# Quantised x transposed as byte pairs, centred on the way out of PSUM, with the queues of four engines reordered

### What is the reference?

```python
def fake_quant(x, scale, zp):                   # scale 8/255, zp 128
    q = jnp.clip(jnp.round(x / scale + zp), 0, 255)
    return (q - zp) * scale

# x: (2, 512, 1024)   ctx_4096: (2, 1024, 1024)   weight: (1024, 1024)
x = x + tanh(g_xattn) * matmul(fake_quant(layernorm(x)), fake_quant(ctx_4096))
x = x + tanh(g_ffn) * (einsum('bsi,oi->bso', layernorm(x), weight * weight_scale) + bias)
```

### What was edited?

Quantised x stays in bytes, with a place for every tile. TensorE reads two neighbouring bytes as one bf16 element, so a tile is transposed in four blocks instead of eight; in PSUM each element then holds the bytes of the columns 2p and 2p+1. `keep_xT` reads every second byte, takes the zero point off and writes bf16; the context's rows are loaded in the same pair order. The separate pass `centre_x` and the buffer `x_q` are gone. GpSimd, not VectorE, computes the shift `x_delta`. Tile 0's attention steps go first in the front, there are more `fill` matmuls ahead of the later steps, ScalarE casts weights 0 to 3 and GpSimd 4 to 7, and VectorE quantises context chunk 5 and centres chunk 7. Batch 1's x is loaded before the bias and batch 1's context, and all four of its tiles are transposed between the two halves of tile 3's ffn. The diff, cut to its core:

```diff
-    POOL_W = (0, 1, 3, 4, 6, 7)
-    ACT_W = (2, 5)
-    CTX_BY_DVE = (KT - 1,)
+    PAIR = 2
+    PAIRS = KT // PAIR
+    ACT_W = (0, 1, 2, 3)
+    POOL_W = (4, 5, 6, 7)
+    ACT_CTX0 = (0, 1, 2, 3, 4, 6, 7)
+    POOL_CTX0 = (0, 1, 2, 3, 4, 5, 6)
+    AT_ACT = (4, 5)
+    AT_DVE = (0, 1, 2, 3, 6, 7)
...
-    ctx_rows = ctx_kv.rearrange("b (k p) n -> b k p n", p=P)
+    ctx_rows = ctx_kv.rearrange("b (j p r) n -> b j r p n", p=P, r=PAIR)
+    ctx_in_order = ctx_kv.rearrange("b (k p) n -> b p k n", p=P)
...
-        def xT_banks(t):
-            return (spare_bank if t < TPB else att_bank)[:, :].bitcast(bf16).rearrange("p (s d) -> p s d", s=2)
+        def T_place(t):
+            return (t % 2, t // 2) if t < TPB else (t // 2 % 2, t % 2)
+
+        def pairs_T(t):
+            bank = spare_bank if t < TPB else att_bank
+            s, h = T_place(t)
+            return bank[:, :].bitcast(bf16).rearrange("p (s h c) -> p s h c", s=2, h=2)[:, s, h, :]
+
+        def bytes_T(t):
+            bank = spare_bank if t < TPB else att_bank
+            s, h = T_place(t)
+            return bank[:, :].bitcast(u8).rearrange("p (s h j m r) -> p s h j r m", s=2, h=2, j=PAIRS, r=PAIR)[:, s, h]
+
+        def bank_T_count(t):
+            return t + 1 if t < TPB else t + 2 - t % 2
+
+        def aT_pairs(t):
+            return aT[:, t % SLOTS, :, :].rearrange("p (j r) m -> p j r m", r=PAIR)
...
-            for k in range(KH):
+            for t in range(TPB, NT):
+                load_x(t)
+            sp.dma_start(bias_g[:, :], bias.partition_broadcast(P)).then_inc(bias_in, 16)
+            for k in range(KT):
                 load_ctx(1, k)
-            load_x(TPB)
-            for k in range(KH, KT):
-                load_ctx(1, k)
-            sp.dma_start(bias_g[:, :], bias.partition_broadcast(P)).then_inc(bias_in, 16)
-            for t in range(TPB + 1, NT):
-                load_x(t)
...
+                pool.wait_ge(x_alpha_ready, t + 1)
+                pool.wait_ge(x_nmean_ready, t + 1)
+                nc.gpsimd.tensor_scalar(x_delta[:, t:t + 1], x_nmean[:, t:t + 1], x_alpha[:, t:t + 1], zero1, ALU.mult,
+                                        ALU.add).then_inc(x_delta_ready, 1)
...
-            pool.wait_ge(quant_ready, 2)
+            pool.wait_ge(quant_ready, 3)
+            centre_ctx(0, 0)
             x_root(1)
-            centre_ctx(0, 0)
             centre_ctx(0, 1)
             x_root(2)
             centre_ctx(0, 2)
...
             centre_ctx(0, 4)
             centre_ctx(0, 5)
             centre_ctx(0, 6)
-            pool.wait_ge(x_q_ready, TPB)
-            cast_w(0)
-            cast_w(1)
             y_root(0)
-            cast_w(3)
             cast_w(4)
+            cast_w(5)
             y_root(1)
             cast_w(6)
             cast_w(7)
-            pool.wait_ge(att_done, TPB)
             y_root(2)
+            y_root(3)
+            x_root(4)
             centre_ctx(1, 0)
+            x_root(5)
+            scale_bias()
             centre_ctx(1, 1)
-            y_root(3)
             centre_ctx(1, 2)
+            x_root(6)
             centre_ctx(1, 3)
-            x_root(4)
+            add_bias(0)
+            x_root(7)
             centre_ctx(1, 4)
             centre_ctx(1, 5)
-            x_root(5)
+            add_bias(1)
             centre_ctx(1, 6)
             centre_ctx(1, 7)
-            x_root(6)
-            pool.wait_ge(bias_in, 16)
-            nc.gpsimd.tensor_scalar(bias_g[:, :], bias_g[:, :], tanh_g[:, 1:2], 1.0, ALU.mult,
-                                    ALU.mult).then_inc(bias_ready, 1)
-            pool.wait_ge(bias_ready, 1)
-            add_bias(0)
-            x_root(7)
-            for t in range(1, TPB):
-                add_bias(t)
+            add_bias(2)
+            add_bias(3)
...
             def quantise_x(t):
                 act.wait_ge(x_delta_ready, t + 1)
-                if t > 1:
-                    act.wait_ge(x_q_ready, t - 1)
-                nc.scalar.activation(x_u8[:, t % 2, :], y[:, t, :], ACT.Identity, bias=x_delta[:, t:t + 1],
+                nc.scalar.activation(x_u8[:, t, :], y[:, t, :], ACT.Identity, bias=x_delta[:, t:t + 1],
...
             def keep_xT(t):
-                act.wait_ge(xT_ready, t + 1)
-                nc.scalar.copy(aT[:, t % SLOTS, :, :].rearrange("p k m -> p (k m)"), xT_banks(t)[:, t % 2, :]).then_inc(aT_ready, 1)
+                act.wait_ge(xT_ready, bank_T_count(t))
+                nc.scalar.activation(aT_pairs(t), bytes_T(t), ACT.Identity, bias=nzero1[:, :]).then_inc(aT_act, 1)
...
+            quantise_ctx(0, 7)
+            for k in ACT_W:
+                cast_w(k)
             normalise(0)
-            cast_w(5)
             keep_high(0)
             normalise(1)
+            keep_high(1)
+            normalise(2)
+            normalise(3)
             quantise_ctx(1, 0)
-            keep_high(1)
+            keep_high(2)
             quantise_ctx(1, 1)
-            normalise(2)
+            quantise_x(4)
             quantise_ctx(1, 2)
+            quantise_x(5)
             quantise_ctx(1, 3)
             quantise_ctx(1, 4)
-            normalise(3)
-            keep_high(2)
+            keep_high(3)
+            quantise_x(6)
             quantise_ctx(1, 5)
-            quantise_x(4)
+            quantise_x(7)
             quantise_ctx(1, 6)
             quantise_ctx(1, 7)
-            quantise_x(5)
-            keep_high(3)
-            quantise_x(6)
-            quantise_x(7)
-            for t in range(TPB, NT):
+            for t in AT_ACT:
...
-            def x_shift(t):
-                dve.wait_ge(x_nmean_ready, t + 1)
-                dve.wait_ge(x_alpha_ready, t + 1)
-                nc.vector.tensor_scalar(x_delta[:, t:t + 1], x_nmean[:, t:t + 1], x_alpha[:, t:t + 1], zero1, ALU.mult,
-                                        ALU.add).then_inc(x_delta_ready, 1)
-
             def quantise_x(t):
                 dve.wait_ge(x_delta_ready, t + 1)
-                nc.vector.tensor_scalar(x_u8[:, t % 2, :], y[:, t, :], x_alpha[:, t:t + 1], x_delta[:, t:t + 1], ALU.mult,
+                nc.vector.tensor_scalar(x_u8[:, t, :], y[:, t, :], x_alpha[:, t:t + 1], x_delta[:, t:t + 1], ALU.mult,
                                         ALU.add).then_inc(x_u8_dve, 1)
 
-            def centre_x(t):
-                if t == 0:
-                    dve.wait_ge(x_u8_dve, 1)
-                else:
-                    dve.wait_ge(x_u8_act, t)
-                if t >= SLOTS:
-                    dve.wait_ge(xT_ready, t - SLOTS + 1)
-                nc.vector.tensor_scalar(x_q[:, t % SLOTS, :], x_u8[:, t % 2, :], zero1, None, ALU.subtract).then_inc(x_q_ready, 1)
-
             def keep_xT(t):
-                dve.wait_ge(xT_ready, t + 1)
-                nc.vector.tensor_copy(aT[:, t % SLOTS, :, :].rearrange("p k m -> p (k m)"),
-                                      xT_banks(t)[:, t % 2, :]).then_inc(aT_dve, 1)
+                dve.wait_ge(xT_ready, bank_T_count(t))
+                nc.vector.tensor_scalar(aT_pairs(t), bytes_T(t), zero1, None, ALU.subtract).then_inc(aT_dve, 1)
+
+            def quantise_ctx(k):
+                dve.wait_ge(ctx_in[k], 16)
+                nc.vector.tensor_scalar(ctx_u8[:, k, :], ctx_raw[:, k, :], inv2[:, :], zero2, ALU.mult,
+                                        ALU.add).then_inc(ctx_u8_dve, 1)
+
+            def centre_ctx(k):
+                dve.wait_ge(ctx_u8_ready, u8_count(0, k))
+                nc.vector.tensor_scalar(ctx_q[:, k, :], ctx_u8[:, k, :], zero2, None, ALU.subtract).then_inc(ctx_q_dve, 1)
...
             x_moments(0)
-            x_shift(0)
             quantise_x(0)
-            centre_x(0)
+            keep_xT(0)
             x_statistics(1)
-            keep_xT(0)
-            x_shift(1)
-            x_half_statistics(2, 0)
-            centre_x(1)
-            x_half_statistics(2, 1)
-            x_moments(2)
+            x_statistics(2)
             keep_xT(1)
-            x_shift(2)
             x_statistics(3)
-            centre_x(2)
-            x_shift(3)
             keep_xT(2)
-            centre_x(3)
-            last = KT - 1
-            dve.wait_ge(ctx_in[last], 16)
-            nc.vector.tensor_scalar(ctx_u8[:, last, :], ctx_raw[:, last, :], inv2[:, :], zero2, ALU.mult,
-                                    ALU.add).then_inc(ctx_u8_dve, 1)
-            dve.wait_ge(ctx_u8_dve, 1)
-            nc.vector.tensor_scalar(ctx_q[:, last, :], ctx_u8[:, last, :], zero2, None,
-                                    ALU.subtract).then_inc(ctx_q_dve, 1)
-
+            quantise_ctx(5)
+            keep_xT(3)
+            centre_ctx(7)
             add_attention(0)
...
             y_statistics(2)
-            keep_low(1)
             add_attention(3)
             y_statistics(3)
+            keep_low(1)
             add_ffn(0)
             x_statistics(4)
-            x_shift(4)
             x_statistics(5)
             keep_low(2)
```

(224 more changed lines are left out.)

### Where does the old version spend its time?

One profiled execution on the slowest core, in us unless ns is written; L12 is line 12 of the kernel. 1 busy time (PEld: TensorE's weight loads), 2 busy tenths in 40 slices (PEclk: granted clock), 3 DMA queues, 4 the chain that ended last, 5 costly groups with the idle time before them and its releaser, 6 DMA issues.

```text
span 119.2 us, 1776 instructions
## 1 busy us (share of the span) xinstructions
PE 105.4 (88%) x657; PEld 58.7 (49%) x662; DVE 88.0 (74%) x143; ACT 51.5 (43%) x49; POOL 60.9 (51%) x66
## 2 busy tenths in 40 slices
PE   3987649999899999999942999999999999999990
PEld 3976425454446455464512444446455464464570
DVE  0669795948685996998998003888987999999321
ACT  4034969460993999934295300043527012030000
POOL 3313589772973659846999600022209999500000
PEclk9999999999999999999999589999999999999999
DMA  3999999999999993000044403000000040040431
GB/s 98 285 352 422 422 408 414 404 407 410 412 408 405 411 405 157 0 0 3 0 176 180 180 0 155 21 0 0 0 0 5 0 176 0 0 175 1 176 121 63
DMA packets 6489, 21.62 MB, mean 181 GB/s; under 512 B 848, under 2 KB 1104, under 8 KB 6480
## 3 DMA queue, kind: packets, MB, share of 16 engines
q1 hardware_dynamic: 6336, 21.50, 46.2%
q10 hardware_dynamic: 144, 0.00, 0.1%
HBM read 17.31 MB, written 4.19 MB: 180 GB/s over the span
## 4 chain that ended last, share of the span: by engine, by line
PE 54%; DVE 17%; POOL 8%; issue 7%; DMA 6%; ACT 5%; SPq 1%; DVEq 0%; POOLq 0%
PE spare_bank L732 15%; PE ffn_bank L732 10%; DMA y<-x 6%; PE att_bank L715 5%; PE yT_bank L715 5%; DVE x_q L476 5%; POOL ctx_q L274 5%; PE ffn_bank L777 4%; PE ffn_bank L715 4%; PE spare_bank L715 3%; DVE x_stats L441 3%; PE yT_bank L706 2%; DVE y L487 2%; POOL x_alpha L261 2%; DVE y L520 2%
## 5 line engine op out<-in xcount | busy, mean ns | idle before, releaser
L287 POOL TENSOR_TENSOR y<-y,bias_g 128x1024 f32<-128x1024 f32 x8 | 22.9, 2886 | 0.1
L357 ACT ACTIVATE ctx_u<-ctx_raw,par,inv 128x1024 uint8<-128x1024 f32 x15 | 18.0, 1231 | 4.9 <-DMA ctx_raw<-ctx_kv 4.9
L380 ACT ACTIVATE norm<-y,y_beta,y_alpha 128x1024 f32<-128x1024 f32 (+1 forms) x9 | 10.2, 1142 | 19.0 <-POOL y_beta L269 16.8
L266 POOL TENSOR_TENSOR y_alpha<-y_var,neg_half 128x1 f32<-128x1 f32 x8 | 4.4, 550 | 26.8 <-DVE y_var L491 26.8
L274 POOL TENSOR_SCALAR ctx_q<-ctx_u,nzero 128x1024 bf16<-128x1024 uint8 x15 | 16.9, 1137 | 1.5 <-ACT ctx_u L357 1.5
L732 PE MATMUL spare_bank<-w,n_hi 128*128 128x512 f16 x64 | 14.6, 379 | 0.8 <-ACT n_hi L387 0.8
L715 PE MATMUL att_bank<-ctx_q,aT 128*128 128x512 bf16 x46 | 11.8, 380 | 3.7 <-POOL ctx_q L274 3.7
L732 PE MATMUL spare_bank<-w,n_lo 128*128 128x512 f16 x64 | 14.6, 379 | 0.0
L544 DVE SCALAR_TENSOR_TENSOR w_differs<-w,w_raw 128x1024 uint8<-128x1024 f16 x8 | 14.2, 1789 | 0.0
L441 DVE BATCH_NORM_STATS2 x_stats<-y 128x6 f32<-128x512 f32 x16 | 10.4, 681 | 4.4 <-DMA y<-x 4.4
L732 PE MATMUL ffn_bank<-w,n_lo 128*128 128x512 f16 x48 | 12.5, 422 | 0.0
(11 more groups left out here) (78 smaller groups left out, 159.2 us busy)
## 6 DMA issues: line engine op xcount, KB each, us to landing
ctx_raw<-ctx_kv SPq DMA_DIRECT2D x16, 512.0 KB, 14.1
w_raw<-w_t SPq DMA_DIRECT2D x8, 512.0 KB, 15.7
y<-x SPq DMA_DIRECT2D x7, 512.0 KB, 16.2
out<-y SPq DMA_DIRECT2D x7, 512.0 KB, 2.6
y<-x SPq DMA_DIRECT2D x2, 256.0 KB, 3.1
bias_g<-bias SPq DMA_DIRECT2D x1, 512.0 KB, 16.0
out<-y SPq DMA_DIRECT2D x1, 256.0 KB, 2.0
out<-y SPq DMA_DIRECT2D x2, 128.0 KB, 2.0
```

Source lines behind the costliest of these rows:

```text
L287: nc.gpsimd.tensor_tensor(y[:, t, :], y[:, t, :], bias_g[:, :], ALU.add).then_inc(y_bias_ready, 1)
L357: nc.scalar.activation(ctx_u8[:, k, :], ctx_raw[:, k, :], ACT.Identity, bias=zero2, scale=inv2[:, :]).then_inc(ctx_u8_ready, 1)
L380: nc.scalar.activation(norm[:, t % 2, cols], y[:, t, cols], ACT.Identity, bias=y_beta[:, t:t + 1], scale=y_alpha[:, t:t + 1]).then_inc(nor ...
```

### How fast was the old version?

| | us |
|---|---|
| median of 3 executions | 120.68 (120.28 to 121.01) |
| the profiled execution | 120.99 |
| its span in the trace | 119.2 |
| PE busy in the span | 105.4 (88%) |
| DVE, POOL, ACT busy | 88.0, 60.9, 51.5 |
| PE busy of 9 to 17 us | 4.46 of 8 |
| PE busy of 33 to 49 us | 15.98 of 16 |
| eight transposes of x on PE, in the chain | 0.45 |
| sixteen matmuls of 512 columns on PE, in the chain | 3.45 |
| first transpose of batch 1's x starts on PE | 56.37 |
| chain that ended last: PE, DVE, POOL | 54%, 17%, 8% |

### Did it help?

Faster: a run takes 5.1% less time than it did.

The changed kernel takes 114.66 us (median of 4, 113.94 to 114.90) against 120.72 us before (median of 4): ratio 0.9491, 95% interval 0.9437 to 0.9545, so about 5% faster. A second measurement gave 114.68 against 120.57 us, ratio 0.9527 [0.9479, 0.9575]. Ratios here leave out disturbed executions, so one can differ a little from the quotient of two medians.

What follows compares the result with a forecast made beforehand. TensorE was taken to bound the kernel, with work queued from 33 us on except for one hole. Terms: 120.7 - 7 - 1.3 + 0.8 = 113.2 us; 113.0 us was given, range 111.2 to 116.0 us.

Steps and rivals of the forecast that it cites:

- The middle: From batch 1's first x transpose to attention 4: closing TensorE's hole in the fourth tile's ffn saves about 7 us.
- the forecast's count of the queues: Batch 1's x: by counting the engines' queues, x tile 7 is quantised near 56 us, before it is needed.
- The cause within the middle: Fourth tile's ffn: transposes wait for VectorE's centring of x tiles 6 and 7, 5.10 us beside GpSimd's bias adds.
- The front: Up to the first ffn: tile 0's last step no longer waits behind two tiles' steps and transposes, 1 to 1.5 us earlier.
- Given back at the end: Late in the kernel: GpSimd's three full passes and third bias add may delay VectorE and tile 4's normalisation, 0.5 to 1 us.
- the feared cost: Copies out of PSUM: eight reads of every second byte take three times a plain pass, about 2 us more each.
- The prediction's slower case: VectorE's front queue and before attention 5: slow byte reads in series, late context, ending near 122 us; slower given 0.03.

### Why was the prediction right, and which term of it failed?

The main cause of the gain is that TensorE no longer stops in tile 3's ffn, as the prediction had it. Before, it waited 3.7 us there for VectorE's centring of x tiles 6 and 7, and the 16 matmuls behind that hole then took 5.14 us instead of 3.45 us, at a granted clock of 0.67 in the mean of 5.2 us, so in part at 1.2 GHz and in part at 2.4. Transposing bytes in pairs and centring on the way out of PSUM removes the pass that it waited for. With that part alone, for batch 1 alone, the kernel took 113.84 us on a chip where the whole change took 114.68 us and the kernel before 120.57 us, and attention 4, the first product behind the hole, started at 64.20 us, against 64.25 us with the whole change and 71.19 us before.

- **The middle, 7 us forecast: 6.98 us measured.** The forecast took the wait, the low clock behind it and half of the transposes out of the stretch up to attention 4. From the first ffn to attention 4 the stretch went from 38.17 to 31.19 us. Of that, 3.7 us are the wait, 1.7 us the clock and 0.9 us the 16 transposes saved; some 0.6 us is left, by my reading the pipeline draining and filling at each stop. The clock's 1.7 us are not lost in every execution: two of 19 further ones of the kernel before kept a granted clock of 1.00 and took 119.13 and 119.18 us. Tile 7 was in bytes at 57.65 us where the forecast's count of the queues said 56 us, still two microseconds early.
- **The cause within the middle.** The prediction named the two passes being slow beside GpSimd's bias adds (5.10 us for two). Holding only those adds back in the old kernel brought them to 0.75 us each and the kernel to 117.43 us, 1.5% less than the kernel before beside it; TensorE still waited 1.70 us there, for ScalarE's copies of tiles 4 and 5. The passes were held rather than slowed: each ended 0.55 us after the add that was under way when it began (adds to 61.95 and 64.70 us, passes to 62.50 and 65.25 us). By my reading this is contention for SBUF: the passes read and write SBUF only, while `keep_xT`, reading PSUM, took 1.28 us with GpSimd idle (from 8.60 us) and with it centring context (from 60.79 us), and the split into `n_lo`, with one input in PSUM, took 1.23 us in the midst of a bias add (from 54.03 us), 1.22 us in the mean. The Trainium skill, GPSIMD Engine Reference, section 1, Specifications, lists the SBUF interfaces as shared with VectorE, with contention when VectorE's instruction is in a two-port mode or has two SBUF inputs; the 0.75 us against 2.55 us of this case agree with it.
- **The hole had more than one key.** Keeping the separate pass but taking the new order of queues and loads closed it too (116.38 us, 2.5% less than the kernel before by the ratio). Each change alone was enough, so their gains do not add; the order's share is nil once the bytes are transposed, which the forecast, summing over the change as a unit, did not separate.
- **The front, 1 to 1.5 us forecast: nothing measured. This is the term that failed.** The step was "tile 0's last step no longer waits behind two tiles' steps and their transposes". It no longer did, yet the first ffn started at 33.06 us where it had started at 33.02 us. The traces show three things in the way, but no run put the old front back alone, so how the 1.3 us divide among them stays open. What comes ahead of the steps is late: in one trace of the changed kernel the chain to the first ffn begins with the load of x tile 2, which landed at 12.20 us (11.58 us with the context loaded in plain rows), in the other with TensorE's 80 warm-up transposes, which took 6.89 us (5.90 to 7.11 us over eight traces). GpSimd's queue now holds tile 3's root and shift behind a context chunk, and ScalarE idles 1.64 us for it. And the steps put behind tile 0's have to be done all the same: three steps of tile 3, 1.29 us, stand directly ahead of the first ffn. The last is, by my reading, the error of thought: a chain was shortened in a stage where TensorE was busy for 8.82 of 9 us (17 to 26 us, before), so it could give little more than the transposes saved, and after the change TensorE idled 1.21 and 0.66 us of the same 9 us in the two traces.
- **Given back at the end, 0.5 to 1 us forecast: 0.74 us measured, in part by luck.** As forecast, VectorE stood 4.46 us for GpSimd's late bias adds, and its list runs late from there on. Transposing tile 4's y took 1.06 instead of 0.87 us. The last ffn started 0.10 us late in the chain and took 5.36 instead of 5.20 us: VectorE's low part of tile 7 was ready at 102.40 us, and the last ffn's first matmul started at 102.54 us. These 0.45 us are in both traces of the changed kernel. The last 0.26 us are chance: from the final sum to the end of the span the eight traces took 2.82 to 3.13 us.
- **The centring on the way out, the feared cost.** A read of every second byte took 1.28 us on VectorE and 1.11 us on ScalarE, where plain copies had taken 0.68 and 1.01 us. The prediction's slower case asked for about 2 us more for each; measured were 0.6 and 0.1 us more. The Trainium skill, VectorE: DVE Perf Modes, section "Why PSUM operands drop a tier", says that a PSUM operand rules out the two-port modes. At its 0.96 GHz and one element a cycle, 1,024 elements are 1.07 us, an estimate from that page; the 1.28 us measured lie above it, the 0.75 us of the pass between SBUF and SBUF below.

The forecast's terms add up to 113.2 us, 113.0 us was given and 114.66 us measured: the missing front accounts for 1.3 us of the difference.

### What carries over to other kernels?

When a busy engine has one hole, find everything that could close it and try the smallest thing alone: here one part of the edit gave all of the gain, and the rest cost 0.8 us. Shortening a chain in a stage where the bounding engine is already full can bring little unless that engine's own work shrinks as well; that is argued from the busy time here and was not tried alone. What a pass between SBUF and SBUF on VectorE takes depends on what GpSimd does at that moment (0.75 or 2.55 us here); fold it into a copy out of PSUM that is there anyway. And before a small shift in the front is put down to an edit, look at where its chain begins: here, by the chain, the length of the warm-up alone moved it by 0.83 us.

### What was not expected of the hardware?

Two VectorE passes of 1,024 bytes to bf16 took 5.10 us beside GpSimd's float32 adds and 0.75 us each without them, a factor of 3.4, and each ended 0.55 us after the add that was running when it began. The adds that began while such a pass was under way took 2.79 us, the one that began without took 2.35 us.

Loading a [128, 1024] float32 tile as every second row of 4 KB, instead of 128 rows in succession, left the steady rate as it was (407 to 418 GB/s from 9 to 26 us) but lowered the rate from 2.5 to 8.5 us in all three traces that had it, 276 to 287 against 310 to 343 GB/s, and the first chunk came 0.85 us later in the mean. Why only the first loads suffer was not tried.

The same 80 warm-up transposes took 5.90 to 7.11 us from one trace to another. And the clock does not fall alike in every execution: of eight executions of the kernel before in one round, two kept a granted clock of 1.00 over the span (119.13 and 119.18 us), four had 0.986 in the mean of it and two 0.972 (121.76 and 122.13 us). Neither cause was looked for.
